# A language-model block on one core: an opening in the order of the data, a last half item on VectorE, and means and variances on ScalarE

### What does this kernel compute?

```python
base = emb_table[ids]; dom = domain_map[ids]                 # gather, 256 channels
h = base + 0.1 * sum_d (dom == d) * ((base @ W_exp[d].T) @ W_proj[d].T)   # 8 domains, 32 wide

x = layernorm(h)                                             # (h - mean) / sqrt(var + 1e-5)
q, k, v = split(x @ Wqkv.T + b); k = k / 4                   # 16 heads of 16
state = (1 - sigmoid(Lambda)) * state + Gamma * outer(v, k)  # a scan over the 1024 tokens
y = (W_static + state) @ q
h = h + y @ out_w.T + out_b

x = layernorm(h)
s = max(|x|) / 127 per token; xq = clip(round(x / s), -128, 127)
out = h + (xq @ wq.T) * s * ws + bias                        # wq, ws: the weight, rounded per row
```

### What was edited?

In the first front the order on every engine follows the data: on TensorE the row of domains (dom) comes ahead of the first product (expand), on VectorE both masks and both normalizations come ahead of the weights of the scan (w_comb and others), on ScalarE the scaling of k's bias (b_scale) comes later, and the rounding of the second weight earlier (bo_hi, w_round before v 0.0, w_int before w_coll). Wakes are added between the steps. For the fronts of items 1 to 3 and the backs of items 0 to 2, the mean and the variance of a token are no longer taken with bn_stats and bn_aggr on VectorE; ScalarE takes a Copy with a running sum and then a Square with a running sum, two of each per half item. In the last back, the second half is normalized and rounded on VectorE, its last addition is made there too, and the output projection's products with the first half of y (attn_pre) are issued ahead of those with the second. The inverse root's small steps move between PSUM and SBUF. The calendars of the other slots move by a slot or two.

```diff
-WAKE = 10
+WAKE = 18
...
 PE_CALENDAR = """
-    -1: wake 0.8, base_t 0.0, base_t 0.1, expand 0.0, dom 0.0, expand 0.1, corr 0.0, corr 0.1, xhat_t 0.0, wake 0.10,
-    xhat_t 0.1, v 0.0, k 0.0, q 0.0, v 0.1, k 0.1, base_t 1.0, q 0.1; 0: dom 1.0; 2: base_t 1.1, expand 1.0, expand
-    1.1, w_t 0.0; 6: corr 1.0, pair0 0.0; 7: pair1 0.0; 8: corr 1.1; 11: w_t 0.1, w_row 0.0; 12: fix 0.0; 15: xhat_t
...
-    3.1; 123: pair1 3.1; 126: fix 3.1; 127: wake 3.10; 139: attn 3.0, attn 3.1, wake 3.20, xq_t 3.0, ffn 3.0, xq_t
-    3.1, ffn 3.1, wake 3.6
+    -1: base_t 0.0, base_t 0.1, wake 0.4, dom 0.0, expand 0.0, expand 0.1, corr 0.0, corr 0.1, wake 0.16, xhat_t 0.0,
+    wake 0.8, xhat_t 0.1, wake 0.3, v 0.0, k 0.0, q 0.0, v 0.1, k 0.1, base_t 1.0, q 0.1; 0: dom 1.0; 2: base_t 1.1,
+    expand 1.0, expand 1.1; 4: w_t 0.0; 5: pair0 0.0; 6: corr 1.0, pair1 0.0; 8: corr 1.1; 10: w_t 0.1; 11: fix 0.0;
...
+    wake 3.8; 138: attn_pre 3.0; 139: attn 3.0, attn_pre 3.1, attn 3.1, wake 3.36, xq_t 3.0, wake 3.4, wake 3.5, ffn
+    3.0, xq_t 3.1, ffn 3.1, wake 3.3
...
 ACT_CALENDAR = """
-    -1: sigmoid 0.0, base_t 0.0, base_t 0.1, domain 0.0, b_scale 0.0, dom 0.0, w_scale 0.0, sqrt1 0.0, xhat 0.0, sqrt1
-    0.1, xhat_t 0.0, xhat 0.1, xhat_t 0.1, v 0.0, k 0.0, q 0.0, bo_hi 0.0, v 0.1, bo_mid 0.0, k 0.1, w_round 0.0,
-    bo_lo 0.0, domain 1.0, q 0.1; 2: base_t 1.0; 4: dom 1.0; 5: base_t 1.1; 7: w_t 0.0; 8: sqrt1 1.1, w_t 0.1; 9: xhat
...
+    -1: sigmoid 0.0, base_t 0.0, domain 0.0, base_t 0.1, dom 0.0, w_scale 0.0, sqrt1 0.0, xhat 0.0, sqrt1 0.1, xhat_t
+    0.0, xhat 0.1, xhat_t 0.1, bo_hi 0.0, w_round 0.0, v 0.0, bo_mid 0.0, b_scale 0.0, k 0.0, bo_lo 0.0, q 0.0, v 0.1,
+    k 0.1, q 0.1; 3: base_t 1.0, domain 1.0; 4: dom 1.0; 5: base_t 1.1, w_t 0.0; 6: moments1 1.0; 7: w_t 0.1; 8:
+    moments1 1.1, sqrt1 1.1, xhat 1.0, xhat 1.1; 11: w_row 0.0; 12: xhat_t 1.0, xhat_t 1.1; 15: v 1.0, k 1.0; 23: v
+    1.1, y 0.0; 24: k 1.1; 26: q 1.0; 30: base_t 2.1; 32: domain 2.0; 35: base_t 2.0; 37: dom 2.0; 39: moments1 2.0, y
+    0.1; 42: q 1.1, moments1 2.1, sqrt1 2.1; 43: xhat 2.0, xhat 2.1, xhat_t 2.0, moments2 0.0; 44: xhat_t 2.1,
+    moments2 0.1, sqrt2 0.1; 46: v 2.0, xhat2 0.0; 48: xhat2 0.1; 49: v 2.1, k 2.0; 51: quant 0.0; 52: k 2.1; 53: xq_t
+    0.0, quant 0.1, xq_t 0.1; 56: y 1.0; 60: q 2.0; 62: base_t 3.1; 64: domain 3.0; 67: base_t 3.0; 69: dom 3.0; 71:
+    moments1 3.0, y 1.1; 74: q 2.1, moments1 3.1, sqrt1 3.1; 75: xhat 3.0, xhat 3.1, xhat_t 3.0, moments2 1.0; 76:
...
 DVE_CALENDAR = """
-    -1: w_ret 0.0, mask 0.0, w_comb 0.0, mask 0.1, stat1 0.0, w_amax 0.0, rstd1 0.0, stat1 0.1, rstd1 0.1, w_coll 0.0,
-    bo_less 0.0, w_lag 0.0, bo_less2 0.0, w_int 0.0; 1: mask 1.0, qk 0.0; 3: mask 1.1; 5: stat1 1.0, gv0 0.0, gv1 0.0;
-    7: stat1 1.1; 8: rstd1 1.1; 11: qk 0.1; 26: gv0 0.1, gv1 0.1; 31: qk 1.0; 33: mask 2.0; 35: mask 2.1, gv0 1.0; 39:
...
+    -1: w_ret 0.0, mask 0.0, mask 0.1, stat1 0.0, rstd1 0.0, stat1 0.1, rstd1 0.1, w_amax 0.0, w_comb 0.0, bo_less
+    0.0, bo_less2 0.0, w_int 0.0, w_coll 0.0, w_lag 0.0; 1: mask 1.0, qk 0.0; 2: mask 1.1, gv0 0.0; 4: stat1 1.0; 6:
+    gv1 0.0; 8: stat1 1.1; 9: rstd1 1.1; 12: qk 0.1; 26: gv0 0.1; 27: gv1 0.1; 31: qk 1.0; 33: mask 2.0; 35: mask 2.1,
...
+    119: scaled 2.1; 121: gv0 3.1, gv1 3.1; 135: stat2 3.0, rstd2 3.0, stat2 3.1, amax 3.0, rstd2 3.1, normal 3.1,
+    amax 3.1, whole 3.1, scaled 3.0, scaled 3.1, last_out 3.1
...
         def tiles(n, c, h):
 
-            if c == (0, NC - 1)[n]:
+            if on_vector(n, c):
                 return slice(2 * h, 2 * h + 2), 1
             return slice(0, TT), 2
+
+        def on_vector(n, c):
+
+            return c == (0, NC - 1)[n]
 
         def taken(eng, name, c, h):
 
...
             def bias(c, _):
 
-                pool.wait_ge(s_xhat[1], 2 * c + 2)
+                pool.wait_ge(s_xhat[1], 2 * c + (2 if c < NC - 1 else 1))
+                if c == NC - 1:
+                    pool.wait_ge(s_last, 1)
...
+            def moments(n, name):
+
+                def step(c, h):
+                    taken(act, name, c, h)
+                    two = range(2 * h, 2 * h + 2)
+                    done = 2 * (c - 1 if n == 0 else c) + h + 1
+                    for t in two:
+                        last = act.activation(junk[:, 0, t % 2], tok[:, TT * c + t, :], ACT.Copy,
+                                              scale=-1.0 / (HD * DIM), accum_out=mv[:, n, t, 0:1])
+                    last.then_inc(s_mean[n], 1)
+                    act.wait_ge(s_mean[n], done)
+                    for t in two:
+                        last = act.activation(junk[:, 1, t % 2], tok[:, TT * c + t, :], ACT.Square,
+                                              bias=mv[:, n, t, 0:1], scale=1.0 / HD, accum_out=mv[:, n, t, 1:2])
+                    last.then_inc(s_var[n], 1)
+                return step
+
             def sqrt(n):
                 def step(c, h):
                     of, halves_ = tiles(n, c, h)
                     act.wait_ge(s_var[n], 2 * c + h + 1)
-                    act.activation(sd[:, n, of], ve[:, n, of], ACT.Sqrt).then_inc(s_sqrt[n], halves_)
+                    act.activation(sd[:, n, of], mv[:, n, of, 1], ACT.Sqrt, bias=eps[:]).then_inc(s_sqrt[n], halves_)
                 return step
...
                     dve.tensor_tensor(tok[:, two, :], scr_two[bank], tok[:, two, :], ALU.add).then_inc(s_free[bank], 1)
+                    if not on_vector(n, c):
+                        return
                     taken(dve, name, c, h)
                     for t in (2 * h, 2 * h + 1):
                         last = dve.bn_stats(bn[:, n, t, :], tok[:, TT * c + t, :])
                     link(last)
                     for t in (2 * h, 2 * h + 1):
                         last = dve.bn_aggr(mv[:, n, t, :], bn[:, n, t, :])
-                    link(last)
-                    two = slice(2 * h, 2 * h + 2)
-                    dve.tensor_scalar(ve[:, n, two], mv[:, n, two, 1], LNEPS, None, ALU.add).then_inc(s_var[n], 1)
+                    last.then_inc(s_var[n], 1)
                 return step
...
-                    r0, prod, fix = root[:, n, of], nr[:, n, 0, of], nr[:, n, 1, of]
+                    r0, ps = root[:, n, of], nr[:, n, of]
+                    prod, fix = step_of[:, n, 0, of], step_of[:, n, 1, of]
                     link(dve.reciprocal(r0, sd[:, n, of]))
                     link(dve.scalar_tensor_tensor(prod, mv[:, n, of, 1], LNEPS, r0, ALU.add, ALU.mult))
                     link(dve.scalar_tensor_tensor(fix, prod, -0.5, r0, ALU.mult, ALU.mult))
-                    link(dve.scalar_tensor_tensor(rstd[:, n, of], fix, 1.5, r0, ALU.add, ALU.mult))
-                    dve.scalar_tensor_tensor(nmr[:, n, of], mv[:, n, of, 0], -1.0, rstd[:, n, of], ALU.mult,
-                                             ALU.mult).then_inc(s_rstd[n], halves_)
+                    link(dve.scalar_tensor_tensor(ps, fix, 1.5, r0, ALU.add, ALU.mult))
+                    dve.tensor_copy(rstd[:, n, of], ps)
+                    dve.scalar_tensor_tensor(nmr[:, n, of], mv[:, n, of, 0], -1.0 if on_vector(n, c) else float(HD), ps,
+                                             ALU.mult, ALU.mult).then_inc(s_rstd[n], halves_)
                 return step
 
             def amax(c, h):
 
-                dve.wait_ge(s_xhat[1], 2 * c + h + 1)
+                if (c, h) == (NC - 1, 1):
+                    dve.wait_ge(s_last, 1)
+                else:
+                    dve.wait_ge(s_xhat[1], 2 * c + h + 1)
                 if c >= 1:
                     taken(dve, "ffn", c - 1, h)
                 two = slice(2 * h, 2 * h + 2)
                 link(dve.tensor_reduce(am[:, two], tmp_b[:, two, :], AX.X, ALU.max, apply_absolute_value=True))
                 link(dve.tensor_scalar(xs[:, two], am[:, two], QEPS, 1.0 / QMAX, ALU.max, ALU.mult))
                 dve.reciprocal(xinv[:, two], xs[:, two]).then_inc(s_amax, 1)
+
+            def normal(c, h):
+
+                dve.wait_ge(s_rstd[1], 2 * c + h + 1)
+                dve.wait_ge(s_out, 2 * c + h - 1)
+                for t in (2 * h, 2 * h + 1):
+                    last = dve.tensor_scalar(tmp_b[:, t, :], tok[:, TT * c + t, :], rstd[:, 1, t:t + 1],
+                                             nmr[:, 1, t:t + 1], ALU.mult, ALU.add)
+                last.then_inc(s_last, 1)
+
+            def whole(c, h):
+
+                dve.wait_ge(s_amax, 2 * c + h + 1)
+                for t in (2 * h, 2 * h + 1):
+                    last = dve.tensor_scalar(tmp_b[:, t, :], tmp_b[:, t, :], xinv[:, t:t + 1], ROUND, ALU.mult, ALU.add)
+                link(last)
+                filled(dve, "xq_t", c - 1, h)
+                two = slice(2 * h, 2 * h + 2)
+                dve.tensor_scalar(xq[:, two, :], tmp_b[:, two, :], -ROUND, None, ALU.add).then_inc(s_last, 1)
+
+            def last_out(c, h):
+
+                dve.wait_ge(s_h2b, c + 1)
+                dve.wait_ge(s_out, 2 * c + h)
```

(94 more changed lines are left out.)

7 lines of the change are left out of this document (removed).

### What does the profiler show before the change?

The page is one execution under the profiler, slowest core; times in us unless marked ns, Lnnn a source line. Parts: engine busy times, 40 slices in busy tenths (PEclk is TensorE's granted clock), DMA queues, the critical chain, the costliest instruction groups (busy, mean ns, idle before and its releaser), DMA issues.

```text
span 269.7 us, 7625 instructions
## 1 busy us (share of the span) xinstructions
PE 226.7 (84%) x3184; PEld 167.2 (62%) x3184; DVE 213.5 (79%) x438; ACT 87.3 (32%) x181; POOL 186.6 (69%) x98
## 2 busy tenths in 40 slices
PE   5957688879899879999889999997978948868925
PEld 5845654647567567676757776685556725648924
DVE  2049915999969968989999999898999789995741
ACT  7110439400532210245831023476101124300270
POOL 4950005999989599993998499949792999920041
PEclk9968799999999999999999999999997986988995
DMA  5591014620063812003720204074003140020002
GB/s 159 140 291 38 2 39 122 217 86 9 4 153 86 262 53 79 3 2 84 212 61 2 94 26 118 2 204 129 26 2 120 43 115 0 2 80 2 0 1 78
DMA packets 19442, 21.24 MB, mean 79 GB/s; under 512 B 2416, under 2 KB 13904, under 8 KB 19408
## 3 DMA queue, kind: packets, MB, share of 16 engines
q1 hardware_dynamic: 18640, 18.65, 23.7%
q0 software_dynamic: 768, 2.11, 2.9%
HBM read 14.98 MB, written 5.77 MB: 77 GB/s over the span
## 4 chain that ended last, share of the span: by engine, by line
PE 53%; DVE 22%; issue 12%; ACT 4%; DMA 3%; POOL 2%; SPq 2%; DVEq 0%; ACTq 0%
PE scr L914 10%; PE y_ps L1048 8%; PE w_ps L1031 7%; PE scr L928 5%; DVE zz L832 4%; PE scr L904 3%; PE scr L967 3%; PE scr L943 3%; PE scr L868 3%; PE scr L891 3%; PE q_ps L994 2%; DVE e_hg L803 2%; DVE tok_dom L632 2%; DVE bn L635 2%; PE y_ps L994 1%
## 5 line engine op out<-in xcount | busy, mean ns | idle before, releaser
L434 POOL TENSOR_TENSOR uu<-vg,kk 128x1024 f32<-128x1024 f32 x64 | 149.7, 2374 | 48.6 <-DMA vg<-v_far 42.9
L832 DVE TENSOR_TENSOR zz<-e_hg,q_ps 128x1524 f32<-128x1524 f32 x32 | 55.3, 1729 | 0.0
L803 DVE TENSOR_TENSOR_SCAN e_hg<-decay,w_ps 128x512 f32<-128x512 f32 x32 | 39.0, 1218 | 2.7 <-PE w_ps L1031 2.1
L1031 PE MATMUL w_ps<-uu,comb 128*32 128x128 f32 x1024 | 36.2, 284 | 4.0 <-POOL uu L434 4.0
L1031 PEld LDWEIGHTS w_ps<-uu,comb 128*32 128x32 f32 x1024 | 28.4, 114 | 11.7 <-issue 7.2
L1048 PE MATMUL y_ps<-zz,coll 128*32 128x128 f32 x768 | 28.5, 283 | 6.8 <-DVE zz L832 6.8
L1048 PEld LDWEIGHTS y_ps<-zz,coll 128*32 128x32 f32 x768 | 20.2, 112 | 19.4 <-issue 8.7
L393 POOL TENSOR_TENSOR tok_dom<-tok_dom,bf 128x1024 f32<-128x1024 f32 x4 | 8.7, 2186 | 22.1 <-ACT tmp_b L522 22.1
L818 DVE TENSOR_TENSOR zz<-e_hg,q_ps 128x512 f32<-128x512 f32 x32 | 21.8, 681 | 0.0
L891 PE MATMUL scr<-emb_t,wexp 128*128 128x256 f32 x64 | 16.8, 417 | 3.7 <-issue 3.1
L385 POOL DMA_INDIRECT tok_dom<-in_table,ids_sb x16 | 15.4, 964 | 6.4 <-issue 4.1
(11 more groups left out here) (113 smaller groups left out, 371.1 us busy)
## 6 DMA issues: line engine op xcount, KB each, us to landing
vg<-v_far SPq DMA_DIRECT2D x32, 256.0 KB, 4.3
v_far<-v_sb SPq DMA_DIRECT2D x8, 256.0 KB, 3.1
out_h<-tok_dom SPq DMA_DIRECT2D x8, 256.0 KB, 2.2
k_far<-kk SPq DMA_DIRECT2D x12, 128.0 KB
...
tok_dom<-in_table,ids_sb POOLq DMA_INDIRECT x16, 4.0
...
```

What stands on the lines that cost most here:

```text
L434: pool.tensor_tensor(uu[:, g % NU, two], v_of.to_broadcast(shape), k_of.to_broadcast(shape), ALU.mult).then_inc(s_u, 1)
L803: dve.tensor_tensor_scan(states(g).rearrange("p a m -> p (a m)"), decay[:, NA * n:NA * (n + 1)].rearrange("p a m -> p (a m)"), w.rearrange ...
L832: dve.tensor_tensor(z, e.to_broadcast(shape), q.to_broadcast(shape), ALU.mult).then_inc(s_z, 1)
L1031: last = pe.matmul(w_ps[32 * hp:32 * hp + 32, g % NW, a], comb[:, NA * n + a, hp], uu[:, g % NU, hp, a], start=True, stop=True, skip_group ...
```

### How long did it take before?

| | |
|---|---|
| time, three runs | 268.43, 271.20 and 271.94 us, median 271.2 |
| the profiled execution | 271.48 us, of which the span shown below is 269.7 us |
| PE busy (matmuls) | 226.7 us, 84% |
| DVE busy | 213.5 us, 79% |
| POOL busy | 186.6 us, 69% |
| ACT (ScalarE) busy | 87.3 us, 32% |
| POOL's waits for rows of v from memory | 42.9 us in 7 waits, the longest, the first one, 24.9 us |
| ACT, one 128x256 normalization | 591 ns |
| DVE, one 128x256 of bn_stats, one bn_aggr | 419 ns, 174 ns |
| chain that ended last | PE 53%, DVE 22%, issue 12%, ACT 4%, DMA 3% |

### Faster or slower?

The edit saved 5.2% of the run time.

The changed kernel takes 255.16 us (median of 10 runs, 254.04 to 257.77) against 269.75 us (10 runs, 267.63 to 271.97): the ratio is 0.948, with a 95% interval of 0.944 to 0.952, so about 14.6 us are gone. The profiled execution took 254.56 us, its span is 252.7 us.

What follows compares the result with a forecast made beforehand. It took a serial path to bound the opening, nearly full TensorE and VectorE the middle, and ScalarE waits, projection and last addition the end: 271.2 - 6.5 - 4 = 260.7 us, predicted as 260.5, range 254.5 to 266.5.

Steps and rivals of the forecast that it cites:

- the opening: Before the first products: one serial path shortened, v starting near 28 us, not 34.90, and POOL's products about 6.5 us earlier.
- the middle: Between opening and last back: statistics leave VectorE, but TensorE stays nearly full; counted as nothing won, 1 us either way.
- the end: Last back: second half on VectorE, early projection half, cheaper last addition and a shorter wake together save about 4 us.
- 4.43 us of weight building: Opening, VectorE: the weight build ahead of the second mask leaves the serial path, 4.43 us.
- 1.9 of clock: Opening, TensorE: both expansions are fed without the gap that made the second take 3.75 us; about 1.9 us back.
- 1.0 of a late bias: Opening: the domain row is no longer held behind a bias that had not landed, about 1 us.
- a weight rounding that ScalarE now does ahead of v: Opening, ScalarE: rounding the second weight ahead of v costs about 1 us, set against the opening's gains.
- TensorE keeps all its work, so little of that reaches the end: Middle: about 14 us of statistics leave VectorE, but TensorE, busy 57.68 of 60 us, keeps its work; nothing won.
- The feared delay behind ScalarE: Item boundaries, strongest opposing case: longer statistics make v and k 4 us late at all three; about 273 us, no gain.
- The second half on VectorE: Last back: the second half no longer waits on ScalarE behind the first half's rounding; saves about 1.5 us.
- The early half of the projection: Last back: half of the 1.89 us projection is issued early, about 1.3 us for the first half and its chain.
- The shorter wake ahead of the last collect: Last back: a shorter wake before the last collect, given no size of its own, within the end's about 4 us.

### Why was the prediction right, and where it was off?

The forecast was 260.5 us, with 254.5 to 266.5 as its range, and faster by over 2% at 0.86. It measured 255.16 us, inside the range near its lower end. The direction and the main cause held; the opening, the middle and the end were each off in size, and that their errors had opposite signs helped, which is luck: the end was put 2.5 us too high, the opening 1 to 2 too low, the middle 3.7 too low. Another 1.5 us come from the start of the sum: it took off from 271.2 us, the median of three runs of the kernel before, and ten runs gave 269.75. So the gain was forecast at 10.7 us and measured at 14.6.

**The main cause is the opening.** With the new opening alone the kernel before fell from 269.26 to 261.61 us; with the weights of the combination put back ahead of the second mask, one entry of one calendar, the changed kernel went from 255.16 to 264.27 us. The second half's mask, which had stood behind VectorE's building of those weights until 23.4 us, starts at 15.1. The scans stand behind the first products for v, and these start at 25.67 us in place of 34.90 in the profiled executions, and at 26.30 to 27.10 in three more kernels with this opening.

**The opening's size: 6.5 us forecast at POOL's first product, 8.7 measured** (7.8 to 8.6 in the three others). The forecast added 4.43 us of weight building, 1.9 of clock and 1.0 of a late bias as if they stood in a row, less 1 us for a weight rounding that ScalarE now does ahead of v; these make 6.3, which it gave as 6.5. But they did not stand in a row. One holder of the second mask was the weights of the combination: a wait of 1.46 us for their tables, until 18.07 us, then 0.92 us of preparation and the 4.43, until 23.4. The other was the domain row and, at the lower clock, the second expansion, which ended near 20.5 us and was hidden behind the first. Each was taken by itself: the kernel before with the weights' building alone moved behind both normalizations took 267.76 us in place of 269.62, 1.9 us less; the changed kernel with the domain row alone put back behind the first expansion and the bias took 260.54, 5.4 us more. The mask came 8.2 us earlier, and another 1.0 came between mask and v. The weight rounding held nothing up: after it ScalarE still waited 0.61 us for the products for v. The half us between v (9.2 us earlier) and POOL (8.7) lies in the trip of v's rows through memory: from the issue of their store to the issue of the load behind it it took 2.83 us in place of 2.35.

**A step that the forecast didn't look at** is VectorE's part of that rounding. In the kernel before it fell beside POOL's first products, and two groups that take 0.47 and 0.42 us in the changed kernel took 4.35 and 2.58 us there, right ahead of the first scan, which came 9.7 us after POOL's first product and 7.2 in the changed kernel. That this is worth 2.5 us is not shown: with the same late rounding and only the weights of the combination moved, it was 7.6 us.

**The clock** behaved as forecast: in the kernel before, eight matmuls of the second expansion took 3.75 us at a granted 0.50 (1.2 GHz) after 3.06 us without matmuls; in the changed kernel, the sixteen of both expansions take 3.67 us at 1.00 (2.4 GHz), one right behind the other. The Trainium skill, in "TensorE: Matmul & The Clock Gate", section "What's actually happening", describes these two levels, the lower one after idleness; the trace agrees.

**The middle: nothing forecast, about 3.7 us measured.** With the statistics of all fronts and backs put back on VectorE the kernel took 258.88 us. The step that failed is "TensorE keeps all its work, so little of that reaches the end". It was read from one window, 120 to 180 us, where TensorE is busy 57.68 of 60 us, and applied to all. In the last item's scans VectorE is busy 42.91 of 45.10 us and TensorE 35.01, and there the move gives 1.7 us. And over 95% busy is not full: in the second and third item's scans the move gives 1.2 and 0.5 us, out of the 2.2 and 2.3 us in which TensorE stood idle; the first item's gives 0.3. The work that left VectorE was also less than the forecast's 14 us: VectorE is busy 198.4 us in the changed kernel and 209.2 with the statistics back, 10.8 us more. The feared delay behind ScalarE did not come: four passes of a half took 2.0 us, not over 2.4, a Copy with a sum 407 ns and a Square 501 against 591 ns for the normalization that the estimate took, and VectorE went on with its products meanwhile.

**The end: 4 us forecast, 1.5 measured** from the last product with q to the end of the span (23.4 to 21.9 us). The wakes put in to fill the gaps were too many, which the forecast didn't look at: the second half's rounded rows waited 1.8 us for TensorE behind them. They also bought something: the last transposes and the last products took 0.58 and 1.01 us in the kernel before, at a granted clock of 0.50, and 0.39 and 0.60 in the changed one at 1.00. With 26 in place of 36 of them ahead of the first half's transposes and 3 in place of 9 behind these, the kernel took 253.61 us, and the matmuls still ran at full clock. The second half on VectorE saved 1.0 us, not 1.5, from its bias term to its rounded rows (5.0 to 4.0 us), as the two rounding steps took 1.57 us beside POOL's 2.17 us addition, where the two normalizing steps of the same size took 0.74 without it. The early half of the projection saved 0.9, not 1.3 (from the copy of y to VectorE's first addition 2.9 us before, 2.0 after): TensorE reaches it only at 232.1 us, when the copy of the last of y has begun. The last addition went from 1.09 us on POOL to 0.69 on VectorE, as forecast. The shorter wake ahead of the last collect, left with some 0.8 us of the 4, gave 0.1: from the end of the last product with q to the copy of y it is 1.4 us before and 1.3 after.

**The rest** of the gain, about 3 us after 7.7 for the opening and 3.7 for the statistics, was not tried by a run of its own. Two of the kernels differ by it: the kernel before with the new opening alone (261.61 us), and the changed kernel with the statistics back on VectorE (258.88). Between their traces 1.5 us lie in the last back (23.4 and 21.9 us), 0.9 in the scans (193.3 and 192.4 us from the first scan to the end of the last product with q), where the slots were shifted, and 0.8 ahead of the first scan, within the spread of the openings.
